# Zero products in six gaps of TensorE, in the two phases of an eight-layer kernel that run eight experts

## The chip, the cores and the metric

The kernel runs on all 8 cores of one Trainium2 chip. Each core works alone on one sequence of 512 tokens of 128 channels; all weights are read by every core. The time is that of the slowest core, in device microseconds (us), so an edit counts only as far as it moves the core that ends last.

## The reference, cut to what matters

Eight layers follow one another, each with a residual sum and a layer norm behind it: attention, experts, attention, a gated network, attention, experts, attention, experts. The change touches the first and the last of the three expert layers.

```
# layer 0, experts: top 2 of 8, hidden width 352 each, the coefficient multiplies x
m   = tokens of expert e
h   = silu((x*c_e) @ w1[e]) * ((x*c_e) @ w3[e])
out = sum over e of h @ w2[e]
# layer 3, experts: top 2 of 8, hidden width 512 each, the coefficient multiplies the output
h   = gelu_tanh(x @ w1[e].T + b1[e])
out = sum over e of c_e * (h @ w2[e].T + b2[e])
x   = layernorm(x + out)
```

All 8 experts are computed for all tokens, with a coefficient of zero where a token did not choose the expert.

## The kernel before, in words

Every phase is a block with one hand-written program for each engine; semaphores order them. Activations lie transposed (channels on the 128 partitions, 512 tokens along the free side). Each product in full precision is made of three TensorE products (lines 738, 739 and 740 of `product`): the high part of the weight by the high and by the low part of the data, and the low part of the weight by the high part of the data.

**The first experts' phase** (`experts0_phase`) cuts the 8 x 352 hidden rows into UNITS0 = 22 units of 128. TensorE's loop over k issues `first(k)` (gate and up, six products into two pairs of banks) and, LAG = 6 units behind, `second(k - 6)` (three products that add to `out_bank`). Ahead of some units `coefficient_rows` spreads the coefficients of the unit's experts over the partitions (two products of line 944). Between the two, VectorE multiplies gate and up by the coefficients (`scale`, lines 1099 and 1100), ScalarE takes the silu (line 1049), GpSimd multiplies (line 1071), ScalarE makes the high part (`hi_part`, line 1019) and VectorE the low part (`lo_part`, line 1104). `first(k)` waits for `scaled` of unit k - 2, `second(k)` for the low part of unit k. The first four units are multiplied before the coefficients are known; at k = 6 TensorE has issued all that it may and waits for VectorE. For k = 22 to 27 only `second` is left: this is the tail. Then VectorE adds the residual (`acc`, line 1141), TensorE turns it back (line 987), VectorE and GpSimd make the norm, VectorE and ScalarE write the rows, and the next attention phase begins with its transposes of `x_sb` (line 265).

**The last experts' phase** (`experts3_phase`) has 32 units of 128 rows, four to an expert, and the loop issues `first(k)` and `second(k - 4)`. The coefficients are multiplied at the end of an expert, by VectorE (`add_expert`, lines 1615 to 1620). At k = 10 TensorE waits for `base_read`: VectorE must have read the bias rows out of `c_bank` (line 1662) before the first `coefficient_rows` may write there. Behind the last `second`, VectorE adds the last expert (line 1620), TensorE turns the result back (line 1537), and the norm ends the kernel.

**Zero products.** `keep_clock_up` multiplies a tile of zeros (128x128 by 128x512, bf16) into a bank that is not in use. It stands in the kernel before at 27 places, among them 12 at k = 6 of the first experts' phase and 18 behind the transposes at its end. The clock that the throttle grants to TensorE is in the profile for every stretch: 1.00 is 2.4 GHz, 0.50 is 1.2 GHz.

Of the kernel before, what the change touches and what calls it, by code (L numbers as in the profile page):

```python
# [14 lines left out]
P = 128  # L15
# [54 lines left out]
def keep_clock_up(nc, bank, const, times):  # L70

    for _ in range(times):
        nc.tensor.matmul(bank, const["zeros"][:, 0:P], const["zeros"][:, :], start=True, stop=True)  # L73


def attention_phase(nc, semaphores, name, x_sb, cats, params, const, causal, alibi, pre_norm, residual, prefetch,
# [603 lines left out]
E8 = 8  # L680
HID0, UNITS0 = 352, E8 * 352 // P
# [162 lines left out]
def experts0_phase(nc, semaphores, x_sb, weights, const, small, I):  # L844
# [5 lines left out]
    with ctx:  # L850
# [6 lines left out]
        def sem(label):  # L857
            return semaphores.new(f"m0_{label}")
# [7 lines left out]
        _, views = in_weights(weights, I, MOE0)  # L866
        raw = views["m0_w"].rearrange("p (u c) -> p u c", u=UNITS0)
        kind_of, kinds = units_of_experts(HID0, UNITS0)
        KINDS = len(kinds)
# [22 lines left out]
        g_bank, u_bank, c_bank = ([pb(f"{n}_bank{i}") for i in range(2)] for n in "guc")  # L892
        misc, out_bank = pb("misc"), pb("out_bank")
# [9 lines left out]
        hid_psum, early_read, c_psum, c_ready = sem("hid_psum"), sem("early_read"), sem("c_psum"), sem("c_ready")  # L903
# [19 lines left out]
        @block.tensor  # L923
        def _(pe):
            def first(k):

                wait_weights(pe, k)
                if 2 <= k < EARLY + 2:
                    pe.wait_ge(early_read, min(k - 1, EARLY))
                elif k >= EARLY + 2:  # L930
                    pe.wait_ge(scaled, k - 1)
                for bank, at in ((g_bank, GATE), (u_bank, UP)):
                    m = product(nc, bank[k % 2][:, :], w_parts, x_parts, (slice(None), k % WRING, at),
                                (slice(None), slice(None)), True, True)
                m.then_inc(hid_psum, 1)

            def coefficient_rows(n):

                if n >= 2:
                    pe.wait_ge(c_ready, n - 1)  # L940
                if n == KINDS // 2:
                    pe.wait_ge(pick_ready, 2)
                for i, part in enumerate(coefT_parts):
                    m = nc.tensor.matmul(c_bank[n % 2][:, :], pick[:, n, :], part[:, :], start=(i == 0), stop=(i == 1))
                m.then_inc(c_psum, 1)

            def second(k):
                pe.wait_ge(hid_lo, k + 1)
                product(nc, out_bank[:, :], w_parts, hid[k % HRING], (slice(None), k % WRING, DOWN),
                        (slice(None), slice(None)), k == 0, k == UNITS0 - 1).then_inc(hid_used, 1)  # L950

            for t in range(NT):
                m = nc.tensor.transpose(misc[:, t * P:(t + 1) * P], x_sb[:, t, :], ident[:, :])
            m.then_inc(xT_psum, 1)
            keep_clock_up(nc, out_bank[:, :], const, 3)
            pe.wait_ge(*const["small_loaded"])
            pe.wait_ge(xT_ready, 1)
            for t in range(NT):
                m = nc.tensor.matmul(logits[:, t, :], xT[:, t * P:(t + 1) * P], router[:, :], start=True, stop=True)
            m.then_inc(logits_psum, 1)  # L960
            keep_clock_up(nc, out_bank[:, :], const, 2)
            pe.wait_ge(x_parts_ready, 1)
            for k in range(EARLY):
                first(k)

            pe.wait_ge(coef_ready, 1)
            for t in range(NT):
                m = nc.tensor.transpose(misc[0:E8, t * P:(t + 1) * P], coef[:, t, :], ident[:, :])
            m.then_inc(coefT_psum, 1)
            keep_clock_up(nc, out_bank[:, :], const, 10)  # L970
            pe.wait_ge(pick_ready, 1)
            pe.wait_ge(coefT_parts_ready, 1)
            ahead = 0
            for k in range(EARLY, UNITS0 + LAG):
                for _ in range(2):
                    if ahead < KINDS and first_unit[ahead] <= k + 1:
                        coefficient_rows(ahead)
                        ahead += 1
                if k == LAG:
                    keep_clock_up(nc, out_bank[:, :], const, 12)  # L980
                if k < UNITS0:
                    first(k)
                if k >= LAG:
                    second(k - LAG)
            pe.wait_ge(acc_ready, 1)
            for t in range(NT):
                nc.tensor.transpose(y_banks[t][:, 0:D], acc[:, t * P:(t + 1) * P], ident[:, :]).then_inc(y_psum, 1)
            pe.wait_ge(c_ready, KINDS)
            keep_clock_up(nc, c_bank[0][:, :], const, 18)

        @block.scalar
# [391 lines left out]
def experts3_phase(nc, semaphores, x_sb, weights, const, small, I, out, stored):  # L1383
# [4 lines left out]
    with ctx:  # L1388
# [12 lines left out]
        _, views = in_weights(weights, I, MOE3)  # L1401
# [18 lines left out]
        hid_bank, out_bank = [pb(f"hid_bank{i}") for i in range(4)], [pb(f"out_bank{i}") for i in range(2)]  # L1420
        misc, c_bank = pb("misc"), pb("c_bank")
# [46 lines left out]
        @block.tensor  # L1468
        def _(pe):
            def first(k):  # L1470

                e, i = k // HT3, k % HT3
                if k >= 4:
                    wait_hi(pe, k - 4)
                    pe.wait_ge(lo_ready, k - 3)
                if i == 0:
                    wait_weights(pe, e, 0)
                product(nc, hid_bank[k % 4][:, :], w1, x_parts, (slice(None), e % WRING, slice(i * P, (i + 1) * P)),
                        (slice(None), slice(None)), True, True).then_inc(hid_psum, 1)

            def second(k):
                e, i = k // HT3, k % HT3
                if i == 0 and e >= 2:
                    pe.wait_ge(out_read, e - 1)
                if i == 0:
                    wait_weights(pe, e, 1)
                wait_hi(pe, k)
                pe.wait_ge(lo_ready, k + 1)
                m = product(nc, out_bank[e % 2][:, :], w2, hid[e % 2][i], (slice(None), e % WRING, slice(i * D, (i + 1) * D)),
                            (slice(None), slice(None)), i == 0, i == HT3 - 1)  # L1490
                if i == HT3 - 1:
                    m.then_inc(out_psum, 1)

            def coefficient_rows(e):

                if e == 0:
                    pe.wait_ge(pick_ready, 1)
                    pe.wait_ge(coefT_parts_ready, 1)
                    pe.wait_ge(base_read, 1)
                else:  # L1500
                    pe.wait_ge(c_ready, e)
                if e < 2:
                    keep_clock_up(nc, c_bank[:, :], const, 2)
                for n, part in enumerate(coefT_parts):
                    m = nc.tensor.matmul(c_bank[:, :], pick[:, e, :], part[:, :], start=(n == 0), stop=(n == 1))  # L1505
                m.then_inc(c_psum, 1)

            for t in range(NT):
                m = nc.tensor.transpose(misc[:, t * P:(t + 1) * P], x_sb[:, t, :], ident[:, :])
            m.then_inc(xT_psum, 1)  # L1510
            keep_clock_up(nc, c_bank[:, :], const, 5)
            pe.wait_ge(xT_ready, 1)
            pe.wait_ge(*const["small_loaded"])
            for t in range(NT):
                m = nc.tensor.matmul(logits[:, t, :], xT[:, t * P:(t + 1) * P], router[:, :], start=True, stop=True)  # L1515
            m.then_inc(logits_psum, 1)
            keep_clock_up(nc, c_bank[:, :], const, 4)
            pe.wait_ge(x_parts_ready, 1)
            for k in range(UNITS + HT3):
                if k < UNITS:  # L1520
                    first(k)
                if k == 8:

                    pe.wait_ge(coef_ready, 1)
                    for t in range(NT):
                        m = nc.tensor.transpose(misc[0:E8, t * P:(t + 1) * P], coef[:, t, :], ident[:, :])
                    m.then_inc(coefT_psum, 1)
                if k == 9:
                    pe.wait_ge(coefT_ready, 1)
                    nc.tensor.matmul(c_bank[:, :], b2[:, :], coefT[:, :], start=True, stop=True).then_inc(base_psum, 1)  # L1530
                if k >= HT3:
                    second(k - HT3)
                if k >= 10 and (k % HT3 == 2 or k == 11):
                    coefficient_rows(0 if k == 10 else k // HT3 - 1)
            pe.wait_ge(acc_ready, 1)
            for t in range(NT):
                nc.tensor.transpose(hid_bank[t][:, 0:D], acc[:, t * P:(t + 1) * P], ident[:, :]).then_inc(y_psum, 1)
# [678 lines left out]
```

## Time and profile before

| | |
|---|---|
| median of 3 runs | 482.88 us (482.31 to 518.02) |
| profiled execution, its own time | 483.43 us |
| its span, slowest core (7) | 481.6 us |
| spans of the cores | 472.5 to 481.6 us |
| mean granted clock of the cores | 0.969 to 0.989 |
| TensorE busy, core 7 | 434.7 us (90%) |
| VectorE, ScalarE, GpSimd busy, core 7 | 291.3, 271.0, 163.9 us |

In the rows PE is TensorE, PEld its weight loads, DVE VectorE, ACT ScalarE, POOL GpSimd. The busy time of TensorE counts the modelled end of each product, so that overlapping products look longer than the distance at which they start; the text counts by starts. The run of 518.02 us was disturbed and is left out of comparisons. All cores run the same program; where their spans differ, the rows of one core show what the rows of another would be without some stretch.

### The profile page before, as it was taken

To read this page: it belongs to the slowest core of one execution; us is meant where nothing else is said; L and a number is where in the kernel's file an instruction comes from. 1 tells how busy PE (TensorE), PEld (TensorE's weight loads), DVE (VectorE), ACT (ScalarE), POOL (GpSimd) and SP (SyncE) were. 2 spreads that over 40 slices of the span, in tenths; PEclk is the share of its full clock that TensorE was granted. 3 is DMA by queue.
4 is the path that set the end of the run, shared out by engine and by line. 5 is a ranking of instruction groups with operands and counts; after the bars stand their busy time and mean duration, and the time that the engine had idled before them with its cause. 6 is when DMAs were issued, how large, how long until landed. Compare 5 with 4: busy or idle time off the path is not lost. (4 is left out here: it accounts for less than half of the span.)

```text
span 481.6 us, 8809 instructions; the slowest of 8 cores (472.5 to 481.6 us)
## 1 busy us (share of the span) xinstructions
PE 434.7 (90%) x2301; PEld 279.3 (58%) x2301; DVE 291.3 (60%) x637; ACT 271.0 (56%) x515; POOL 163.9 (34%) x209
## 2 busy tenths in 40 slices
PE   7899999896999989899889989998889989889992
PEld 2564553463666647767547745564576745547771
DVE  6588771459599846666154224666667625746675
ACT  1377667386566615766557332373477654835771
POOL 4200002159599402033425201263323343734400
PEclk9999999998799989999999999999999999978997
DMA  7438910000000007450000002000739000000000
GB/s 220 141 72 189 315 50 1 1 1 2 0 1 0 3 0 261 128 181 1 2 1 2 0 1 83 1 1 0 260 85 316 22 0 2 1 1 1 2 0 22
DMA packets 17206, 28.53 MB, mean 59 GB/s; under 512 B 2660, under 2 KB 14448, under 8 KB 16520
## 3 DMA queue, kind: packets, MB, share of 16 engines
q1 hardware_dynamic: 16724, 27.26, 18.8%
q10 hardware_dynamic: 436, 0.73, 0.6%
q8 instruction: 21, 0.34, 0.3%
q14 instruction: 25, 0.20, 0.1%
HBM read 15.92 MB, written 0.26 MB: 34 GB/s over the span
## 5 line engine op out<-in xcount | busy, mean ns | idle before, releaser
L650 DVE TENSOR_REDUCE a_maxima<-a_banks 128x1 f32<-128x512 f32 (+1 forms) x160 | 95.9, 633 | 35.5 <-PE a_banks L327 25.3
L503 ACT ACTIVATE a_probs<-a_banks 128x512 f32<-128x512 f32 (+2 forms) x160 | 82.2, 565 | 33.6 <-PE a_banks L347 31.7
L324 PE MATMUL a_banks<-a_k_maskT,a_qT 128*128 128x512 f32 (+1 forms) x160 | 68.4, 431 | 0.0
L347 PE MATMUL a_banks<-a_q_shiftT,a_k_maskT 128*128 128x512 f32 (+1 forms) x192 | 65.1, 376 | 3.2 <-ACT a_q_shiftT L497 3.0
L551 POOL TENSOR_SCALAR_AFFINE_SELECT a_probs<-a_probs 128x128 f32<-128x128 f32 (+1 forms) x84 | 27.4, 330 | 65.6 <-ACT a_probs L503 64.3
L324 PEld LDWEIGHTS a_banks<-a_k_maskT,a_qT 128*128 128x128 f32 x160 | 30.3, 190 | 22.6 <-issue 21.4
L365 PE MATMUL a_banks<-a_probs,v_heads 128*32 128x512 f32 (+3 forms) x384 | 39.0, 496 | 0.0
L347 PEld LDWEIGHTS a_banks<-a_q_shiftT,a_k_maskT 128*128 128x128 f32 x192 | 34.3, 190 | 8.2 <-issue 6.4
L73 PE MATMUL a_banks<-zeros 128*128 128x512 bf16 x137 | 35.3, 402 | 0.9 <-PEq L2139 0.8
L1658 DVE TENSOR_TENSOR m_hid_lo<-m_hid_bank,m_hid_hi 128x512 fp32r<-128x512 f32 x32 | 21.6, 688 | 20.5 <-ACT m_hid_hi L1549 13.9
L1071 POOL TENSOR_TENSOR m_up<-m_gate,m_up 128x512 f32<-128x512 f32 x21 | 29.6, 1413 | 8.6 <-ACT m_gate L1049 8.4
L1568 ACT ACTIVATE m_hid_bank<-m_hid_bank,m_b_sb 128x512 f32<-128x512 f32 x32 | 21.2, 665 | 15.8 <-PE m_hid_bank L740 15.8
L1063 POOL TENSOR_TENSOR m_w_lo<-weights,m_w_hi 128x384 fp32r<-128x384 f32 x20 | 25.8, 1295 | 9.5 <-ACT m_w_hi L996 9.5
L738 PE MATMUL m_out_bank<-m_hid_hi,m_w_hi 128*128 128x512 f32 x59 | 24.9, 423 | 2.8 <-DVE m_hid_lo L1104 1.8
L1019 ACT ACTIVATE m_hid_hi<-m_up 128x512 fp32r<-128x512 f32 x22 | 13.9, 632 | 20.1 <-PE m_out_bank L740 16.0
L740 PE MATMUL m_out_bank<-m_hid_hi,m_w_lo 128*128 128x512 f32 x59 | 24.0, 408 | 0.0
L739 PE MATMUL m_out_bank<-m_hid_lo,m_w_hi 128*128 128x512 f32 x59 | 23.9, 405 | 0.0
L327 PE MATMUL a_banks<-mask_qk_sb,ident_b_sb 128*128 128x128 f32 (+1 forms) x96 | 23.2, 242 | 0.0
L73 PEld LDWEIGHTS a_banks<-zeros 128*128 128x128 bf16 x137 | 13.6, 103 | 16.1 <-issue 5.6
L1601 POOL TENSOR_TENSOR m_w_lo<-weights,m_w_hi 128x512 fp32r<-128x512 f32 x15 | 20.0, 1336 | 7.1 <-ACT m_w_hi L1542 5.4
L1104 DVE TENSOR_TENSOR m_hid_lo<-m_up,m_hid_hi 128x512 fp32r<-128x512 f32 x22 | 21.7, 996 | 0.9 <-ACT m_hid_hi L1019 0.9
L636 DVE RECIPROCAL a_r_sum<-a_banks 128x16 f32<-128x16 f32 x12 | 3.1, 256 | 28.4 <-PE a_banks L265 28.4
(367 smaller groups left out, 955.4 us busy)
## 6 DMA issues: line engine op xcount, KB each, us to landing
a_k_maskT<-zeros SPq DMA_DIRECT2D x9, 1024.0 KB, 7.9
weights<-in_m_w SPq DMA_DIRECT2D x1, 4224.0 KB, 18.0
weights<-in_m_w SPq DMA_DIRECT2D x2, 2048.0 KB, 13.1
a_k_maskT<-a_kT SPq DMA_DIRECT2D x36, 64.0 KB, 2.0
weights<-in_f_h SPq DMA_DIRECT2D x2, 1024.0 KB, 9.7
weights<-in_m_w SPq DMA_DIRECT2D x1, 960.0 KB, 5.6
a_tables<-in_rope ACTq DMA_DIRECT2D x1, 512.0 KB
a_tables<-in_rope SPq DMA_DIRECT2D x1, 512.0 KB, 4.9
```

The source lines that it names most:

```text
L73: nc.tensor.matmul(bank, const["zeros"][:, 0:P], const["zeros"][:, :], start=True, stop=True)
L324: m = nc.tensor.matmul(out, qT[g][:, t * P:(t + 1) * P], k_maskT[g][:, j:j + heads, 0:k_len[t]], start=True, stop=not on_pe)
L347: m = nc.tensor.matmul(bank, k_maskT[g][:, j, kt * P:(kt + 1) * P], q_shiftT[pair % 2][:, S - lens[kt]:S], start=True, stop=not masked_on_ ...
L365: m = nc.tensor.matmul(banks[R * j:R * j + R, ACC, S - lens[kt]:S], v_heads[:, kt, g * HG + j, :], probs[:, n % RING, at:at + lens[kt]], s ...
L503: nc.scalar.activation(probs[:, n % RING, 0:width], banks[:, st_bank[n], 0:width], ACT.Exp, scale=exp_scale).then_inc(exp_done, 1)
L551: nc.gpsimd.affine_select(first, first, pattern=[[0, len(at)], [1, P]], compare_op=ALU.is_ge, fill=0.0, base=0, channel_multiplier=-1).the ...
L650: m = V.tensor_reduce(maxima[pair % 2][:, t, blocks[0][1] % 2:blocks[-1][1] % 2 + 1], bank[:, 0:len(blocks) * k_len[t]].rearrange("p (j k) ...
L738: nc.tensor.matmul(out, wh[at_w], xh[at_x], start=start, stop=False)
L739: nc.tensor.matmul(out, wh[at_w], xl[at_x], start=False, stop=False)
L740: return nc.tensor.matmul(out, wl[at_w], xh[at_x], start=False, stop=stop)
L1063: nc.gpsimd.tensor_tensor(w_parts[1][:, k % WRING, :], raw[:, k, :], w_parts[0][:, k % WRING, :], ALU.subtract).then_inc(w_lo_pool, 1)
L1071: nc.gpsimd.tensor_tensor(up[k % RING][:, :], gate[k % RING][:, :], up[k % RING][:, :], ALU.mult).then_inc(gated_done, 1)
```

## The change

A second helper adds zero products to a bank in which a sum is being gathered (neither started nor closed). In the first experts' phase the zero products at k = 6 become 30 instead of 12; each of the six iterations of the tail gets 4 ahead of its `second`; 4 more are issued into `c_bank` between the last `second` and the wait for `acc_ready`, for which the wait on `c_ready` moves ahead of them. The 18 behind the transposes stay. In the last experts' phase 10 are added at k = 10, between `second(6)` and the first `coefficient_rows`, into `out_bank[1]`, and 9 between the last `second` and the wait for `acc_ready`, behind a new wait on `c_ready`. No other engine's program changes.

```
+def keep_clock_up_adding(nc, bank, const, times):
+
+    for _ in range(times):
+        nc.tensor.matmul(bank, const["zeros"][:, 0:P], const["zeros"][:, :], start=False, stop=False)
...
                 if k == LAG:
-                    keep_clock_up(nc, out_bank[:, :], const, 12)
+                    keep_clock_up(nc, out_bank[:, :], const, 30)
+                if k >= UNITS0:
+                    keep_clock_up_adding(nc, out_bank[:, :], const, 4)
                 if k < UNITS0:
                     first(k)
                 if k >= LAG:
                     second(k - LAG)
+            pe.wait_ge(c_ready, KINDS)
+            keep_clock_up(nc, c_bank[0][:, :], const, 4)
             pe.wait_ge(acc_ready, 1)
             for t in range(NT):
                 nc.tensor.transpose(y_banks[t][:, 0:D], acc[:, t * P:(t + 1) * P], ident[:, :]).then_inc(y_psum, 1)
-            pe.wait_ge(c_ready, KINDS)
             keep_clock_up(nc, c_bank[0][:, :], const, 18)
...
                 if k >= HT3:
                     second(k - HT3)
+                if k == 10:
+                    keep_clock_up_adding(nc, out_bank[1][:, :], const, 10)
                 if k >= 10 and (k % HT3 == 2 or k == 11):
                     coefficient_rows(0 if k == 10 else k // HT3 - 1)
+            pe.wait_ge(c_ready, E8)
+            keep_clock_up(nc, c_bank[:, :], const, 9)
             pe.wait_ge(acc_ready, 1)
```

## Rows read from the trace of the kernel before

**Rows 1.** Spans and mean granted clock of three cores.

```profile
core 3: 474.4 us, clock 0.986
...
core 5: 472.5 us, clock 0.989
...
core 7: 481.6 us, clock 0.969
```

**Rows 2.** Core 7, phase boundaries: TensorE transposes by line, count, ns, first to last start.

```profile
L953 PE MATMUL m_misc<-ident_sb,x_sb x4: 272/272/302, 93.3 to 93.6; 128*128 128x128 f32 x4
...
L265 PE MATMUL a_banks<-ident_sb,a_qk_tmp x12: 272/273/300, 86.2 to 397.6; 128*128 128x128 f32 x12
L265 PE MATMUL a_banks<-ident_sb,x_sb x8: 272/272/303, 177.9 to 336.8; 128*128 128x128 f32 x8
```

**Rows 3.** Core 5, the same boundaries.

```profile
L953 PE MATMUL m_misc<-ident_sb,x_sb x4: 272/273/300, 91.6 to 91.9; 128*128 128x128 f32 x4
...
L265 PE MATMUL a_banks<-ident_sb,a_qk_tmp x12: 272/273/300, 84.4 to 392.0; 128*128 128x128 f32 x12
L265 PE MATMUL a_banks<-ident_sb,x_sb x8: 272/273/302, 172.3 to 331.2; 128*128 128x128 f32 x8
```

**Rows 4.** Core 7, stretches: length, busy PE, PEld, DVE, ACT, POOL; granted clock; DMA.

```profile
118.80:127.00 8.20, 8.20 (x18) 5.66 (x19) 4.35 (x7) 4.83 (x9) 5.84 (x4) 0.50 0.00 0
132.00:164.00 32.00, 32.00 (x127) 22.59 (x126) 29.68 (x38) 21.12 (x39) 29.10 (x23) 1.00 0.00 1
171.00:175.00 4.00, 3.64 (x11) 1.70 (x12) 2.55 (x14) 0.34 (x2) 1.01 (x1) 0.58 0.00 0
427.50:437.00 9.50, 9.49 (x20) 5.19 (x21) 3.91 (x6) 3.03 (x5) 3.72 (x4) 0.51 0.00 0
```

**Rows 5.** Core 5, stretches of the same program.

```profile
117.00:120.70 3.70, 3.63 (x9) 2.62 (x9) 3.08 (x6) 2.74 (x5) 3.59 (x3) 0.54 0.00 0
...
168.00:172.00 4.00, 3.97 (x19) 1.59 (x17) 2.54 (x13) 0.70 (x2) 1.01 (x1) 1.00 0.00 0
422.00:432.00 10.00, 9.23 (x35) 5.45 (x35) 5.34 (x9) 5.39 (x9) 3.74 (x4) 1.00 0.00 1
```

**Rows 6.** Core 7, timeline of TensorE at k = 6: start, us, what, [idle before].

```profile
111.72 2.76 PE L73 MATMUL m_out_bank<-zeros 128*128 128x512 bf16 x12
118.80 0.77 PE L738 MATMUL m_g_bank<-m_xT_hi,m_w_hi 128*128 128x512 f32 x1 [4.32 <-DVE m_up L1100]
```

**Rows 7.** Core 5, timeline of TensorE in the tail and behind it.

```profile
159.91 0.39 PE L738 MATMUL m_out_bank<-m_hid_hi,m_w_hi 128*128 128x512 f32 x1
...
160.37 0.40 PE L740 MATMUL m_out_bank<-m_hid_hi,m_w_lo 128*128 128x512 f32 x1
...
161.60 0.47 PE L738 MATMUL m_out_bank<-m_hid_hi,m_w_hi 128*128 128x512 f32 x1 [0.83 <-DVE m_hid_lo L1104]
...
165.58 0.47 PE L738 MATMUL m_out_bank<-m_hid_hi,m_w_hi 128*128 128x512 f32 x1 [0.95 <-DVE m_hid_lo L1104]
...
166.11 0.40 PE L740 MATMUL m_out_bank<-m_hid_hi,m_w_lo 128*128 128x512 f32 x1
...
167.46 0.41 PE L987 MATMUL m_g_bank<-ident_sb,m_gate 128*128 128x128 f32 x2 [0.94 <-DVE m_gate L1141]
...
167.92 4.05 PE L73 MATMUL m_c_bank<-zeros 128*128 128x512 bf16 x18
```

**Rows 8.** Core 7, the 18 zero products at the end of the phase.

```profile
172.03 5.53 PE L73 MATMUL m_c_bank<-zeros 128*128 128x512 bf16 x18
```

**Rows 9.** Core 7, timeline of the middle experts' phase: zero products, then a product.

```profile
323.56 1.04 PE L73 MATMUL m_out_bank<-zeros 128*128 128x512 bf16 x4
324.52 0.49 PE L1240 MATMUL m_u_bank<-m_coefT_hi,m_pick 8*128 8x512 f32 x1
```

**Rows 10.** Core 7, waits of TensorE from 404 to 482 us: total, times, longest.

```profile
PE m_c_bank L73 <- DVE m_misc L1662: 2.2, 1, 2.2
PE m_hid_bank L1537 <- DVE m_acc L1620: 2.1, 1, 2.1
```

More of the change, by code:

```diff
@@ L73, in keep_clock_up, with keep_clock_up_adding @@
         nc.tensor.matmul(bank, const["zeros"][:, 0:P], const["zeros"][:, :], start=True, stop=True)
+def keep_clock_up_adding(nc, bank, const, times):
+    for _ in range(times):
+        nc.tensor.matmul(bank, const["zeros"][:, 0:P], const["zeros"][:, :], start=False, stop=False)
 def attention_phase(nc, semaphores, name, x_sb, cats, params, const, causal, alibi, pre_norm, residual, prefetch,
@@ L979, in _ @@
                 if k == LAG:
-                    keep_clock_up(nc, out_bank[:, :], const, 12)
+                    keep_clock_up(nc, out_bank[:, :], const, 30)
+                if k >= UNITS0:
+                    keep_clock_up_adding(nc, out_bank[:, :], const, 4)
                 if k < UNITS0:
@@ L984, in _ @@
                     second(k - LAG)
+            pe.wait_ge(c_ready, KINDS)
+            keep_clock_up(nc, c_bank[0][:, :], const, 4)
             pe.wait_ge(acc_ready, 1)
@@ L987, in _ @@
                 nc.tensor.transpose(y_banks[t][:, 0:D], acc[:, t * P:(t + 1) * P], ident[:, :]).then_inc(y_psum, 1)
-            pe.wait_ge(c_ready, KINDS)
             keep_clock_up(nc, c_bank[0][:, :], const, 18)
@@ L1532, in _ @@
                     second(k - HT3)
+                if k == 10:
+                    keep_clock_up_adding(nc, out_bank[1][:, :], const, 10)
                 if k >= 10 and (k % HT3 == 2 or k == 11):
                     coefficient_rows(0 if k == 10 else k // HT3 - 1)
+            pe.wait_ge(c_ready, E8)
+            keep_clock_up(nc, c_bank[:, :], const, 9)
             pe.wait_ge(acc_ready, 1)
```

## The prediction

> **What bounds the kernel now.** I read the spans and the granted clock of the cores first, because the time is that of the slowest one. Core 7 needs 481.6 us at a mean clock of 0.969, core 5 only 472.5 us at 0.989 [rows 1]. Both run the same program, so the next view is where their paths part: the starts of the transposes at the phase boundaries. Core 7 enters the first experts' phase at 93.3 us, the next attention phase at 177.9, leaves the last attention phase at 397.6 and ends at 481.6: 93.3 + 84.6 + 219.7 + 84.0 [rows 1, 2]. Core 5 reads 91.6 + 80.7 + 219.7 + 80.5 [rows 1, 3]. The long middle is equal. What parts them is a late start of 1.7 us, which the change does not touch, and the two phases that it edits, 3.9 and 3.5 us.
>
> The third view, stretches with their granted clock, shows why. Core 7 has three stretches at 1.2 GHz in these phases: 118.8 to 127 (0.50), around 171 to 175 (0.58) and 427.5 to 437 (0.51) [rows 4]. Core 5 has one, 117.0 to 120.7 (0.54); at the end of the phase (168 to 172) and across the last phase's coefficient step (422 to 432) it stays at 1.00 [rows 5]. Ahead of each fall TensorE had idled: 4.3 us at k = 6 [rows 6], two waits of 0.8 and 0.95 us in the tail with 0.94 us behind it (core 5's rows show these waits, though there the clock held) [rows 7], and 2.2 us on `base_read` [rows 10]. Between 132 and 164 us TensorE is the bound: on core 7 it is busy 32.00 of 32 us, VectorE 29.68 and GpSimd 29.10 [rows 4]. So what TensorE loses early in this phase is not caught up; core 5 is the kernel with two falls absent and the first one short.
>
> **The change part by part, on core 7.**
>
> *Units of account.* At full clock 18 zero products take 4.05 us [rows 7] and 4 take 1.04 [rows 9]; both sums hold one modelled end, so 14 more cost 3.01, or 0.215 us each from start to start. Full products start 0.23 us apart: 159.91 to 160.37 is two of them [rows 7].
>
> *30 instead of 12 at k = 6.* The 12 start at 111.72; 30 x 0.215 = 6.5 us lets them end at 118.2. TensorE's next product starts at 118.80, released by VectorE's `scale` [rows 6]. So the 18 extra ones lie wholly beside that wait and cost nothing, with 0.6 us to spare; without that cover each would cost 0.215. What they give is the clock: in 118.8 to 127.0, 18 products start in 8.2 us [rows 4]; at 0.23 each, and some 0.2 for the step into and out of the coefficient rows, they need 4.3, so 3.9 us are saved. Core 5 loses in the same way about 3.7 - 9 x 0.23 = 1.6, less a wait, 1.5 [rows 5]. The difference, 2.4, is what the boundaries show: 3.9 less the 1.7 of the next part is 2.2. I take 3.7 for core 7: the loss carried to the end of the phase nearly whole between 1.5 and 3.9. What is next late when TensorE runs ahead is GpSimd (multiply and weight split) and VectorE; if they stop the last 1.5, the gain is 2.2. Both ends stay.
>
> *The end of the phase.* The 18 zero products behind the transposes take 5.53 us on core 7 and 4.05 on core 5 [rows 7, 8], and the next phase's transposes stand behind them on TensorE, so this is on the path; from their start to the next phase it is 177.9 - 172.03 = 5.9 against 172.3 - 167.92 = 4.4 [rows 2, 3, 7, 8]. That is 1.5 us; with 0.2 for the four transposes ahead of them, which ran in the same half-clock stretch, the gain is 1.7 us if the clock holds.
>
> *Four in each of six tail iterations.* This is the cost. 24 x 0.215 = 5.2 us of zero products go into a stretch whose `second`s stand in order on TensorE. Before, its 18 products run from 159.91 to 166.11 + 0.23, 6.4 us [rows 7]; at 0.23 they need 4.1, and the rest is two waits for low parts (0.83 and 0.95 from the modelled ends). After, 18 x 0.23 + 5.2 = 9.3 us with no wait left, as the low parts are then long ready: 2.9 us later. The step from zeros to a full product may cost more: in the middle experts' phase four of them take 323.56 to 324.52 = 0.96 instead of 0.86 [rows 9], and a product behind such a change can give another 0.1. Six times 0.2 makes the upper end 4.1. I take 3.5, the middle, because the row nearest to it is followed by a product of another shape. Could it be below 2.9? Only if the low parts came later than in these rows, and the zeros lay beside waits.
>
> *Four ahead of the residual's wait.* 4 x 0.215 = 0.86 us lie within the wait of 0.94 for `acc` [rows 7], and the bank they write is not the one VectorE reads. Moving the `c_ready` wait is free: the last coefficient rows were read units before. Zero; up to 0.2 if the cover is short.
>
> *Ten at k = 10 of the last phase.* 10 x 0.215 = 2.2 us beside a wait of 2.2 [rows 10]: 0 to 0.2 us of cost. They give the half-clock stretch of 9.5 us back: 20 products [rows 4] that at 0.23 would need 4 us less, some of which falls to VectorE's waits. The boundaries tell what is left: 84.0 against 80.5 on core 5, 3.5 us [rows 1 to 3].
>
> *Nine behind the last `second`.* 1.9 us beside a wait of 2.1 [rows 10]. The new `c_ready` wait stands on TensorE behind all products, and ScalarE's last coefficient rows come before VectorE can begin the last sum, so it delays nothing that ends late. Zero.
>
> **Sum:** -3.7 - 1.7 + 3.5 - 3.5 = -5.4 us. The span becomes 93.3 + 82.7 + 219.7 + 80.5 = 476.2; the profiled execution has 483.43 - 481.6 = 1.83 us around it, so 478.0. It was 0.55 above the median of the runs; on the median the forecast is 482.88 - 5.4 = 477.5 us. Cores 3 and 5, whose mean clock says that they lack the later falls [rows 1], gain some 1.5 to 2 in the first part and pay 3.5: they get slower, to about 476 and 474.5, level with core 7 at most.
>
> **The rivals.**
>
> 1. *The first gain does not carry.* GpSimd is busy 29.10 of 32 us [rows 4]; if it sets the pace once TensorE runs 1.5 us earlier than on core 5, 1.5 is lost again: 479.0. Against it: on core 5, with TensorE 2.2 us ahead of core 7, the pace of the phase was kept. Chance 0.10.
>
> 2. *A fall stays on the slowest core.* The falls do not come on every core, so a shifted program can meet one elsewhere: one left at the end of the phase costs 1.7 (479.2), one in the last phase 3.5 (481.0). For it: core 5 held its clock through the very waits that made core 7 fall, so the place of a fall is not set by the program alone. Against it: after the change none of the three places is idle for more than some 0.6 us. Chance 0.10.
>
> 3. *Slower: the zeros do not hold the clock, and are paid at half of it.* If the fall at the tail comes in spite of them, 18 products and 24 zeros start 0.43 apart instead of 0.23 and 0.215 (18 products in 8.2 us are 0.46 with their steps and waits [rows 4], twice 0.215 is 0.43): 18 x 0.2 + 24 x 0.215 = 8.8 us more, 486.3. It decides once the half-clock part of the tail exceeds 5.4 / 8.8, about six tenths of it. Against it: cores keep 1.00 through 18 zero products behind a phase [rows 5]. Chance 0.03.
>
> 4. *Denser work is granted less.* The change fills some 10 us of the tail and the gaps ahead of it on all cores at once. If the grant fell in that filled tail to the 0.50 that the rows know, the price is that of rival 3, 486.3. But a stretch of 32 us filled to 32.00 was granted 1.00 [rows 4]. Chance 0.01. The Trainium skill ("TensorE: Matmul & The Clock Gate", Part 1) speaks for this rival: it states that a die on which three or more cores run dense matmuls is taken to 13/16 of the clock by a limit on peak current, operands of zeros excepted. By that figure 10 us of tail would cost an estimated 10 x 3/13 = 2.3 us more; the trace of this case does not agree, as said.
>
> 5. *The zeros cost nothing in the tail.* If the low parts come so late that all 24 lie beside waits, 3.5 us fall away: 474.0. Against it: [rows 7] show only 2.1 us of waits there. Chance 0.03.
>
> **How the numbers follow.** The forecast has 0.73. Its own range is 475.5 to 479: the tail by 0.6 either way, the first gain from 3.9 down to 3.0, the late start of core 7 up to 1.7 shorter in another execution (core 5's 91.6 for 93.3). Rivals 1 and 2 reach to 481.0; rivals 3 to 5 are left out. So the range is 475.2 to 480.7. A time under 473.2 would be faster by over 2%, which is about what a measurement of this kernel can tell from no change; only a free tail with an early start gets there: 0.03. Over 492.5 is slower by over 2%; rivals 3 and 4 with a second fall: 0.01. Within 2%: 0.96.
>
> **What would show it.** On the slowest core the granted clock should be 1.00 in all of 110 to 175 us and from 404 to 470. Step 1 is right if the product behind the 30 zeros still waits for `scale`, 0.2 to 0.6 us. The tail is right if its 18 products take 9.3 to 10.5 us with no wait for low parts; the first experts' phase then takes some 82.7 us from its first transpose to the next phase's, on every core, and the last phase 80.5. Cores 3 and 5 should end later than before, and all spans lie closer together, apart by the start alone. I am wrong if any core shows 0.50 inside these phases, if the products of the units wait for GpSimd's weights or VectorE's banks between 119 and 160 us, or if the tail is shorter than 9 us.

## The result, and the profile after

The changed kernel takes **477.11 us** (median of 4 runs, 475.93 to 477.4), the kernel before 482.38 beside it: a ratio of 0.9883 (95% interval 0.986 to 0.9906). The forecast was 477.5 us, within 2%. All medians here and below are of undisturbed executions.

The profiled execution takes 477.37 us, of which the slowest core's span is 475.5, so 1.87 us lie around it (1.83 before). The first view is again the cores' spans with their mean granted clock; it answers [rows 1].

```profile
core 3: 474.5 us, clock 0.995
...
core 5: 475.5 us, clock 0.996
...
core 7: 473.3 us, clock 0.998
```

No core is under 0.995 now, and the slowest is core 5, which with core 1 was the fastest before. All eight spans lie between 472.9 and 475.5, and what is left between them is the time at which a core enters the first experts' phase. The boundaries of core 5 (line, operation, count, ns, first to last start; L959 enters the first experts' phase, L271 is the attention's transposes) answer [rows 2, 3]:

```profile
L959 PE MATMUL m_misc<-ident_sb,x_sb x4: 272/272/302, 93.4 to 93.7; 128*128 128x128 f32 x4
...
L271 PE MATMUL a_banks<-ident_sb,a_qk_tmp x12: 272/273/303, 86.2 to 395.0; 128*128 128x128 f32 x12
...
L271 PE MATMUL a_banks<-ident_sb,x_sb x8: 272/273/301, 175.5 to 334.4; 128*128 128x128 f32 x8
```

That is 93.4 + 82.1 + 219.5 + 80.5 us. Before, core 7 started as late and read 93.3 + 84.6 + 219.7 + 84.0 [rows 2]: 2.5 us came from the first experts' phase, 3.5 from the last, 0.2 from the middle. The same view on the other cores gives 82.1 to 82.2, 219.4 to 219.6 and 80.4 to 80.5 on each of them; before, the first phase lay between 80.7 and 84.8 and the last at 80.4 or 84.0. The stretches of core 5 (length, busy PE, PEld, DVE, ACT, POOL with instructions, granted clock, DMA) answer [rows 4, 5]:

```profile
118.80:127.00 8.20, 8.13 (x32) 5.69 (x33) 7.40 (x11) 6.74 (x13) 6.93 (x5) 1.00 0.00 0
132.00:164.00 32.00, 32.00 (x131) 21.78 (x129) 29.95 (x40) 21.72 (x38) 26.54 (x20) 1.00 0.00 1
171.00:175.00 4.00, 4.00 (x21) 1.78 (x19) 2.68 (x13) 0.70 (x2) 1.01 (x1) 1.00 0.00 0
427.50:437.00 9.50, 8.78 (x35) 5.72 (x34) 6.03 (x9) 5.61 (x11) 4.09 (x5) 1.00 0.00 1
```

In the three stretches that core 7 ran at 1.2 GHz the clock is 1.00, and the same 8.2 us behind k = 6 hold 32 products instead of 18. Last the timeline of TensorE on core 5 (start, length, operation, [idle before it <- what ended that]): at k = 6, the first and last steps of the tail, the end of the phase, and the coefficient step and the end of the last phase. It answers [rows 6 to 8]:

```profile
111.78 6.65 PE L73 MATMUL m_out_bank<-zeros 128*128 128x512 bf16 x30
118.87 0.47 PE L744 MATMUL m_g_bank<-m_xT_hi,m_w_hi 128*128 128x512 f32 x1 [0.44 <-DVE m_up L1109]
...
160.15 1.04 PE L79 MATMUL m_out_bank<-zeros 128*128 128x512 bf16 x4
160.84 0.58 PE L744 MATMUL m_out_bank<-m_hid_hi,m_w_hi 128*128 128x512 f32 x1
161.26 0.39 PE L745 MATMUL m_out_bank<-m_hid_lo,m_w_hi 128*128 128x512 f32 x1
161.48 0.40 PE L746 MATMUL m_out_bank<-m_hid_hi,m_w_lo 128*128 128x512 f32 x1
161.72 1.04 PE L79 MATMUL m_out_bank<-zeros 128*128 128x512 bf16 x4
...
169.31 0.40 PE L746 MATMUL m_out_bank<-m_hid_hi,m_w_lo 128*128 128x512 f32 x1
169.55 1.04 PE L73 MATMUL m_c_bank<-zeros 128*128 128x512 bf16 x4
170.66 0.41 PE L997 MATMUL m_g_bank<-ident_sb,m_gate 128*128 128x128 f32 x2
...
171.12 4.05 PE L73 MATMUL m_c_bank<-zeros 128*128 128x512 bf16 x18
175.47 0.63 PE L271 MATMUL a_banks<-ident_sb,x_sb 128*128 128x128 f32 x4 [0.30 <-PEq L856]
...
422.64 2.33 PE L79 MATMUL m_out_bank<-zeros 128*128 128x512 bf16 x10
...
466.40 2.10 PE L73 MATMUL m_c_bank<-zeros 128*128 128x512 bf16 x9
468.50 0.63 PE L1550 MATMUL m_hid_bank<-ident_sb,m_acc 128*128 128x128 f32 x4
```

The 30 zero products end in time: the next product still waits 0.44 us for VectorE's `scale`. The tail has no wait left, each of its steps takes 161.72 - 160.15 = 1.57 us. The two waits of [rows 10] are filled by the 10 and the 9. The waits of TensorE in the last phase (us in total, times, longest) no longer name either of them:

```profile
PE m_hid_bank L744 <- DVE m_hid_lo L1671: 1.9, 2, 1.3
PE m_out_bank L744 <- DVE m_weighted L1628: 0.7, 1, 0.7
PE m_misc L1535 <- DVE m_coef L814: 0.4, 1, 0.4
PE m_out_bank L744 <- DVE m_hid_lo L1671: 0.2, 1, 0.2
```

Before and after thus agree with the story of the prediction: three falls gone, one cost paid in the tail. Which zero products brought that, and whether the cost had to be paid, the two traces can't say, as everything changed at once. The experiments take the change apart.

### The profile page after: what moved, and what is told of

It reads as the page before. It is cut to its first block and busy times, and to the rows that moved or that the text cites. A ratio compares the mean times of both kernels' runs of the same rounds, so it can differ in the third digit from the quotient of the medians.

```text
span 475.5 us, 8940 instructions; the slowest of 8 cores (472.9 to 475.5 us)
## 1 busy us (share of the span) xinstructions
PE 438.7 (92%) x2366; PEld 279.3 (59%) x2366; DVE 291.2 (61%) x637; ACT 270.8 (57%) x515; POOL 164.8 (35%) x209
## 5 line engine op out<-in xcount | busy, mean ns | idle before, releaser
L509 ACT ACTIVATE a_probs<-a_banks 128x512 f32<-128x512 f32 (+2 forms) x160 | 82.1, 564 | 33.5 <-PE a_banks L353 31.6
```

The source lines that it names most:

```text
L509: nc.scalar.activation(probs[:, n % RING, 0:width], banks[:, st_bank[n], 0:width], ACT.Exp, scale=exp_scale).then_inc(exp_done, 1)
```

## The experiments

The theory was: each of the three falls is brought on by the wait ahead of it, the zeros in that wait remove it, and the tail's zeros cost their own length. The rivals: a fall early in the kernel brings on the later ones, so that one edit does the work of all; or the tail's zeros aren't needed.

The profiled executions give one summary: the length of the two phases on the eight cores, in us, from the same boundaries as above.

| kernel | zeros at k=6 | tail | ahead of the residual | k=10 | first experts' phase | last phase |
|---|---|---|---|---|---|---|
| before | 12 | 0 | 0 | 0 | 80.7 to 84.8 | 80.4 to 80.5 on 3, 84.0 to 84.1 on 5 |
| 30 at k=6 alone | 30 | 0 | 0 | 0 | 79.1 on 6, 80.8 on 2 | 80.6 to 84.2 |
| last phase alone | 12 | 0 | 0 | 10 | 80.6 to 84.9 | 80.3 to 80.5 |
| tail alone | 12 | 24 | 4 | 0 | 83.6 to 85.2 | 80.4 to 84.2 |
| after | 30 | 24 | 4 | 10 | 82.1 to 82.2 | 80.4 to 80.5 |
| without the 24 | 30 | 0 | 4 | 10 | 79.1 to 79.2 | 80.4 to 80.5 |
| two waits only | 30 | 8 | 4 | 10 | 79.1 to 79.2 | 80.4 to 80.6 |
| without 24 and 4 | 30 | 0 | 0 | 10 | 79.1 on 6, 80.8 on 2 | 80.4 to 80.6 |

### 30 zero products at k = 6 alone

```
-                    keep_clock_up(nc, out_bank[:, :], const, 12)
+                    keep_clock_up(nc, out_bank[:, :], const, 30)
```

> The kernel before with one edit: 30 zero products instead of 12 at k = 6 of the first experts' phase. Theory (each place falls and is held by itself): the stretch at 0.50 behind k = 6 is gone on every core and is worth 1.5 to 3.7 us there; the falls at the end of that phase (1.7 us) and at the last phase's coefficient step (3.5 us) still come, on some cores and not on others. Slowest core with both of them: 93.3 + 80.9 + 219.6 + 84.0 = 477.8, a time of 479.7, ratio about 0.994. Rival (the first fall brings on the later ones): no core shows 0.50 behind 130 us, the phase takes 79.2 us and the last one 80.5, a time near 474.5, ratio 0.983.

Measured: 479.5 us, ratio 0.9952 (0.9937 to 0.9967). The fall at k = 6 is gone on all eight cores. The other two are not: cores 5 and 7 fall at the end of the phase, and in the last phase six of eight lose clock, five of them 3.3 us or more. Core 7 in two stretches, the end of the phase and the 8.2 us behind k = 6:

```profile
167.00:171.00 4.00, 3.86 (x12) 1.95 (x13) 2.48 (x13) 0.44 (x2) 1.01 (x1) 0.57 0.00 0
118.80:127.00 8.20, 8.20 (x34) 5.69 (x33) 7.35 (x11) 6.55 (x14) 6.97 (x5) 1.00 0.00 0
```

So an early fall isn't needed for the later ones; each place needs its own filler. Whether an early fall makes a later one likelier stays open: by the granted clock the end of the phase fell on 5 of 8 cores before and on 4 of 8 in the kernel with the last phase alone, which both still fall at k = 6, and on 2 of 8 here, which are few cores to judge by. The size of the end's fall can be read here without the rest: 80.8 - 79.1 = 1.7 us.

### The last phase alone

```
                 if k >= HT3:
                     second(k - HT3)
+                if k == 10:
+                    keep_clock_up_adding(nc, out_bank[1][:, :], const, 10)
```

> The kernel before with one edit: the 10 zero products at k = 10 of the last experts' phase. Theory: the last phase takes 80.5 us on every core instead of 84.0 on those that fell; the first experts' phase stays at 80.7 to 84.8. Slowest core 93.3 + 84.6 + 219.6 + 80.5 = 478.0, time 479.9, ratio 0.993 to 0.994. Rival (the change gains in the last phase by the nine zeros at its end, or by arriving there earlier): the stretch at 0.50 behind the coefficient step stays on some cores and the ratio is 1.000.

Measured: 478.1 us, ratio 0.9924 (0.9909 to 0.9939), a little better than expected. The last phase is 80.3 to 80.5 us on all eight cores, and the first experts' phase keeps its spread. Ten zero products beside a wait of 2.2 us are the part of the change that gains most by itself.

### The tail alone

```
+                if k >= UNITS0:
+                    keep_clock_up_adding(nc, out_bank[:, :], const, 4)
                 ...
+            pe.wait_ge(c_ready, KINDS)
+            keep_clock_up(nc, c_bank[0][:, :], const, 4)
             pe.wait_ge(acc_ready, 1)
```

> The kernel before with the tail of the first experts' phase alone: four zero products in each of its six iterations and four ahead of the residual's wait. Theory (the 24 cost 2.9 us on every core and give 1.7 back only where the clock had fallen at the end of the phase): on cores with a fall there before, 1.2 us slower; the slowest core 93.3 + 85.8 + 219.6 + 84.0 = 482.7, time 484.5, ratio 1.002 to 1.004. Rival (the tail's zeros pay for themselves): ratio 0.997 or less, as 1.7 us are won and nothing lost.

Measured: 482.3 us, ratio 1.0004 (0.9989 to 1.0019). The end of the phase stays at 1.00 on every core, and the phase is 83.6 to 85.2 us: none of it shorter than 83.6, where the kernel before had cores at 80.7. The time doesn't move: the 3 us that the tail costs and the 1.7 that the kept clock gives nearly cancel. By these two numbers it should be 1.3 us slower, a ratio of 1.0027, which is outside the interval. Part of the gap can be read: the fall at k = 6 costs at most 3.1 us here (85.2 - 82.1, on cores 0 and 1, which start early and keep the clock in the last phase), and 2.1 on cores 5 and 7, which end last; on core 7 of the kernel before it was 3.8 (84.6 - 79.1 - 1.7). The time is that of whichever core meets most at once, not the sum of the largest losses. Why no core here lost 3.8 at k = 6 is open.

### The whole change without the tail's 24

```
-                if k >= UNITS0:
-                    keep_clock_up_adding(nc, out_bank[:, :], const, 4)
```

> The changed kernel without the 24 zero products of the tail (the four ahead of the residual's wait, the 30, the 10 and the 9 stay). Theory: the phase loses the 2.9 us of zeros on every core, 79.2 us where the clock holds, and where it falls at the end of the phase 80.9; the slowest core then 93.4 + 80.9 + 219.5 + 80.5 = 474.3, time 476.1, ratio to the kernel before 0.986. Rival 1 (the four ahead of the residual's wait are enough): 1.00 on all cores to 176 us, span 472.6, time 474.4, ratio 0.983. Rival 2 (the tail's waits cost the clock and the whole gain with it): the products of the tail run at 0.50 too, time 478 or more, ratio 0.990 or more.

Measured: 474.3 us, ratio 0.9849 (0.9829 to 0.9868). The theory, which let the falls at the end come back, missed; its rival was right. The first experts' phase is 79.1 to 79.2 us on every core of the profiled execution. In the two others the longest span is 472.6 us, where a core that starts late and falls at the end of the phase ends at 473.1 to 474.0 (the kernel without the four, below); the mean clock of a core alone doesn't tell this, as such a core shows 0.994 there and cores here go down to 0.994 as well. The six kernels below that keep the four, with none of the 24 or only eight of them, agree: in the profiled execution of each the phase differs by 0.1 us at most between the eight cores. The tail and the end of core 7:

```profile
165.65 0.47 PE L744 MATMUL m_out_bank<-m_hid_hi,m_w_hi 128*128 128x512 f32 x1 [0.95 <-DVE m_hid_lo L1111]
...
166.42 1.04 PE L73 MATMUL m_c_bank<-zeros 128*128 128x512 bf16 x4
167.53 0.41 PE L995 MATMUL m_g_bank<-ident_sb,m_gate 128*128 128x128 f32 x2
...
167.99 4.05 PE L73 MATMUL m_c_bank<-zeros 128*128 128x512 bf16 x18
172.34 0.63 PE L271 MATMUL a_banks<-ident_sb,x_sb 128*128 128x128 f32 x4 [0.30 <-PEq L856]
```

Both waits for low parts are back (0.95 here, 0.84 ahead of it), TensorE idles through them, and the 18 zero products behind still take 4.05 us, the length at full clock [rows 7]. So the 24 cost 82.1 - 79.1 = 3.0 us and hold nothing that the four don't hold. They cost less than 24 x 0.215 = 5.2 because part of them lies in those two waits.

### Zeros in the two waits only

```
-                if k >= UNITS0:
+                if k in (UNITS0 + 1, UNITS0 + 5):
                     keep_clock_up_adding(nc, out_bank[:, :], const, 4)
```

> The changed kernel with four zero products at k = 23 and four at k = 27 of the tail, and none in the other four iterations. These are the two iterations whose second waits for a low part (1.0 and 1.1 us from the last issue). Theory (a zero product costs its 0.215 us only where no wait covers it): 0.86 us fits into either wait, the first experts' phase takes 79.1 to 79.3 us as without any, span 470.1 on cores that start early and 472.2 on late ones, ratio 0.985. Rival (a zero product in the tail costs its distance wherever it stands): 8 x 0.215 = 1.7, the phase takes 80.8 us, ratio 0.988.

Measured: 474.2 us, ratio 0.9836 (0.9809 to 0.9862): the same as without any. Core 0, the second of the two places:

```profile
164.27 1.04 PE L79 MATMUL m_out_bank<-zeros 128*128 128x512 bf16 x4
165.38 0.47 PE L744 MATMUL m_out_bank<-m_hid_hi,m_w_hi 128*128 128x512 f32 x1
```

Four zero products take the place of a wait of 0.95 us and the product behind them starts when it did. These eight are free; the 3.0 us are paid for the other sixteen, which stand where TensorE doesn't wait.

### Without the 24 and without the four

```
             pe.wait_ge(c_ready, KINDS)
-            keep_clock_up(nc, c_bank[0][:, :], const, 4)
             pe.wait_ge(acc_ready, 1)
```

(the edit of the kernel without the 24, less this line as well)

> The kernel without the tail's 24 and also without the four zero products ahead of the residual's wait. Theory (the four are what holds the clock at the end of the phase, since it fell on 2 of 8 cores with the 30 alone): the fall at the end is back on one to four of 8 cores, the phase takes 80.8 us there and 79.1 elsewhere, time 475 to 476.2, ratio 0.985 to 0.989, with some cores at a mean clock of 0.991 or below. Rival (the four do nothing; the end fell only because of the stretch at 0.50 or by chance): no core of any execution under 0.994, time 474.4, ratio 0.985.

Measured: 475.5 us (five runs, 475.43 to 475.88), ratio 0.9864 (0.9846 to 0.9883), 1.2 us behind the one with the four and 1.3 behind the one with zeros in the two waits (474.2, on the same chip). The phase is 80.8 us on cores 1 and 4, and 79.1 on the six others. Core 1, from the last wait of the tail on, and a stretch of it:

```profile
165.33 0.47 PE L744 MATMUL m_out_bank<-m_hid_hi,m_w_hi 128*128 128x512 f32 x1 [0.95 <-DVE m_hid_lo L1110]
...
167.22 0.55 PE L994 MATMUL m_g_bank<-ident_sb,m_gate 128*128 128x128 f32 x2 [0.94 <-DVE m_gate L1147]
...
167.99 5.42 PE L73 MATMUL m_c_bank<-zeros 128*128 128x512 bf16 x18
173.71 0.63 PE L271 MATMUL a_banks<-ident_sb,x_sb 128*128 128x128 f32 x4 [0.30 <-PEq L856]
```

```profile
167.00:171.00 4.00, 3.78 (x12) 1.90 (x13) 2.51 (x14) 0.40 (x2) 1.01 (x1) 0.57 0.00 0
```

The transposes and the 18 zero products run at the lower clock again, 5.42 us for 4.05. One wait of 0.94 us, the last of three close together, is what parts a kernel that falls on some cores from one that fell on none; four zero products in it are the whole cure. Whether four in either of the two other waits would do as well, no run shows.

### 44 instead of 30 at k = 6

```
-                    keep_clock_up(nc, out_bank[:, :], const, 30)
+                    keep_clock_up(nc, out_bank[:, :], const, 44)
```

(in the kernel without the 24, one execution)

> The kernel without the tail's 24, and with 44 zero products at k = 6 in place of 30. Theory: 44 x 0.215 = 9.5 us end 2.4 to 2.5 us behind the release by VectorE's scale, and TensorE is the bound from there on, so all of it is lost: the phase takes 81.5 to 81.7 us instead of 79.1, time near 477. Rival (TensorE has slack against GpSimd or VectorE in the units behind): the phase takes less than 80.8 us.

Measured: 474.83 us, under the 477 expected, in an execution in which no core entered the phase later than 91.4 us; the phase is 81.4 to 81.5 us on all cores, 2.3 to 2.4 longer and just under the 81.5 to 81.7 of the theory. Core 5:

```profile
109.83 9.67 PE L73 MATMUL m_out_bank<-zeros 128*128 128x512 bf16 x44
119.15 0.58 PE L744 MATMUL m_g_bank<-m_xT_hi,m_w_hi 128*128 128x512 f32 x1
```

The wait for `scale` is gone, TensorE comes late by itself. The 14 more are 14 x 0.215 = 3.0 us; less the 0.44 that were left of the wait it would be 2.6, and 2.3 to 2.4 is paid to the end of the phase. So 30 fit the gap with little to spare.

### Fewer zero products at the kernel's start

```
-                keep_clock_up(nc, banks[:, IDLE_BANK, :], const, 17)
+                keep_clock_up(nc, banks[:, IDLE_BANK, :], const, 8)
```

(in the kernel without the 24)

> The kernel without the tail's 24, and with 8 zero products instead of 17 ahead of the first transposes of the whole kernel. Those 17 take 4.05 us at full clock and up to 6.5 at half of it, and on cores whose clock rises late the transposes stand behind them: these cores enter the first experts' phase 2 us later. Theory (the zeros themselves make the late start): all cores enter it at 91.0 to 91.4 us, the slowest span is 470.5, time 472.4, ratio 0.980 to 0.981. Rival (the clock makes it: with fewer zeros the clock rises later and the projections behind run at half of it): the entry stays between 91 and 93.3 us or comes later, ratio 0.985 or more.

Measured: 473.6 us, ratio 0.9822 (0.9788 to 0.9855), between the two, and no clear gain over the 474.1 to 474.3 us with 17. What it was after: a core enters the first experts' phase at 90.9 us or up to 2.5 later, and the slowest core is nearly always a late one. In the kernel without the 24, run a second time below, core 1 (early) and core 2 (late) part at these rows, the first fence core 1, the second core 2 (at full clock the 17 take 3.83 us; the 4.05 of the expectation is the length of 18):

```profile
5.61 3.83 PE L73 MATMUL a_banks<-zeros 128*128 128x512 bf16 x17 [0.58 <-PEq L2150]
```

```profile
5.90 6.38 PE L73 MATMUL a_banks<-zeros 128*128 128x512 bf16 x17 [0.88 <-PEq L2150]
```

The first attention's transposes stand behind these 17. With eight instead, they no longer do, but core 1 is late all the same (it enters at 93.0). Its rows, and under them the same product on core 0, which enters at 90.8:

```profile
10.21 0.63 PE L271 MATMUL a_banks<-ident_sb,a_x_plus_bias 128*128 128x128 f32 x4 [2.21 <-DVE a_x_plus_bias L576]
...
11.85 3.47 PE L387 MATMUL a_banks<-a_w_qkv,a_xT 128*128 128x256 f32 x8 [0.38 <-ACT a_xT L451]
```

```profile
11.35 1.97 PE L387 MATMUL a_banks<-a_w_qkv,a_xT 128*128 128x256 f32 x8 [0.37 <-ACT a_xT L451]
```

```profile
11.00:14.00 3.00, 2.62 (x9) 1.79 (x7) 1.03 (x5) 0.71 (x1) 0.00 (x0) 0.69 1.07 347
```

The last fence is core 1's stretch from 11 to 14 us. The nine that were taken away left 2.2 us of idle time on both cores, and on core 1 the clock then fell under the first real products (3.47 us for 1.97, granted 0.69), while core 0 stayed at 1.00. On core 1 the lateness moved from the filler to the work; it was not removed.

### Eight instead of four in the tail

```
-                    keep_clock_up_adding(nc, out_bank[:, :], const, 4)
+                    keep_clock_up_adding(nc, out_bank[:, :], const, 8)
```

(in the changed kernel, one execution)

> The changed kernel with eight zero products in each of the tail's six iterations instead of four. Its question is what one zero product costs in the tail once a wait is covered. If the zeros stand in TensorE's own row and the waits are already filled by four, each of the 24 further ones costs its 0.215 us at full clock: the phase of the first experts goes from 82.1 to 87.3 us on every core, and the kernel from 477 to about 482.3 us. If instead the second four fall into idle time that is still left in the tail (0.9 us each at the waits at k=23 and k=27), the phase grows by 3.4 to 4.5 us only, and the kernel stands at 480.4 to 481.5 us.

Measured: 481.58 us; the phase is 87.2 on one core and 87.3 on seven, 5.2 us over the 82.1 of four: 24 x 0.215 = 5.2. Core 5, two steps of the tail:

```profile
160.59 1.90 PE L79 MATMUL m_out_bank<-zeros 128*128 128x512 bf16 x8
...
163.03 1.90 PE L79 MATMUL m_out_bank<-zeros 128*128 128x512 bf16 x8
```

A step is 2.44 us for 1.57 with four: 0.87 / 4 = 0.217 for each zero product.

### Without the nine at the end

```
             pe.wait_ge(c_ready, E8)
-            keep_clock_up(nc, c_bank[:, :], const, 9)
             pe.wait_ge(acc_ready, 1)
```

(in the kernel without the 24, one execution)

> The changed kernel without the tail's 24 zero products and without the nine ahead of the last turn back. The prediction has the nine at nothing: the last phase stays at 80.4 to 80.6 us on every core and the kernel at 474 to 474.8 us. The rival is that the granted clock falls in the wait ahead of the last transposes and these and the store's work are slower: the last phase 80.9 us or more on some cores with a stretch under 1.00 at its end; the kernel 474.8 to 475.5 us.

Measured: 473.95 us, the last phase 80.4 to 80.7. The clock does fall without them: the last transposes take 1.08 or 1.09 us on six cores, 0.63 on two, and from 463 to 464 us core 5 was granted 0.50. Core 5 of this kernel and, in the second fence, of the kernel without the 24, which has the nine:

```profile
462.86 1.09 PE L1547 MATMUL m_hid_bank<-ident_sb,m_acc 128*128 128x128 f32 x4 [2.09 <-DVE m_acc L1630]
```

```profile
462.88 0.63 PE L1548 MATMUL m_hid_bank<-ident_sb,m_acc 128*128 128x128 f32 x4
```

So the rival has the clock right and the price wrong: only four transposes come behind it, VectorE starts on the first of their banks before the last is written, and the end moves by 0.2 us (80.6 for 80.4 on core 5). A fall costs what stands on TensorE behind it. Nor does this wait of 2.1 us always bring it: in the kernel with the last phase alone, which lacks the nine too, the last transposes take 0.63 to 0.65 us on seven cores and 1.06 on one.

### 15 instead of 18 at three phase ends, and the kernel without the 24 again

```
-            keep_clock_up(nc, c_bank[0][:, :], const, 18)
+            keep_clock_up(nc, c_bank[0][:, :], const, 15)
```

(in the kernel without the 24; likewise at the ends of the gated network's phase and of the second experts' phase)

> The changed kernel without the tail's 24 zero products, and with 15 instead of 18 zero products at the three turns from one phase to the next where the last of them ends after x is ready (the two expert phases and the feedforward phase; x is ready 0.8 us before the next transposes there, and 0.4 us before them at the other turns). If zero products past the end of a wait cost what the tail's do, each of the three turns gives back 0.4 us: the phase of the first experts 78.7 us, the middle 218.6 us, the kernel about 473.1 us (ratio 0.981 against the kernel before). If the turn is set by something else that starts the next phase, nothing moves: 79.1 and 219.5 us, 474.3 us. If three fewer lose the clock, a fall shows at the start of a phase and the time is over 475 us.

> The changed kernel without the tail's 24 zero products once more, beside the one with 15 at three turns, on the same chip. As measured before: 474.3 us, ratio 0.983 to 0.985 against the kernel before, phase of the first experts 79.1 us on every core and no stretch under a granted clock of 1.00 in the two phases. If its clock held only by chance in the first runs, some core shows a phase of 80.8 us and the time is 475.5 us or more.

Measured side by side: 472.6 us with 15 (471.29 to 472.79), ratio 0.9812 (0.9772 to 0.9851), and 474.1 with 18 (472.46 to 474.37), ratio 0.9838 (0.979 to 0.9886); so the 474.3 of before repeats. The phase is 78.6 to 78.7 for 79.1 to 79.2, the middle 218.5 to 218.7 for 219.4 to 219.6: 0.4 and 0.9, as expected. Core 5 at the end of the first experts' phase:

```profile
166.10 3.40 PE L73 MATMUL m_c_bank<-zeros 128*128 128x512 bf16 x15
170.01 0.63 PE L271 MATMUL a_banks<-ident_sb,x_sb 128*128 128x128 f32 x4 [0.50 <-PEq L856]
```

From the start of the zeros to the next transposes it is 3.91 us now, 4.35 with 18 (167.99 to 172.34 above). The last three stood past the point at which x was ready. This kernel is the best of the study. By its phases it is 82.1 - 78.7 + 219.5 - 218.6 = 4.3 us ahead of the changed one; the medians differ by 4.5, but come from different chips, and by the ratios to the kernel before on the same chip it is some 3.4.

## Why the prediction was right, and where it missed

The time came within 0.4 us (477.11 for 477.5), which is closer than the sum was. On the slowest core of each profile, which both enter the first experts' phase at 93.3 to 93.4, the stretch from there to the end shrank from 388.3 to 382.1 us, by 6.2 where the sum had 5.4. Luck hid part of this: the profiled execution of the kernel before was 0.55 us above its median, that of the changed one only 0.26. Step by step on these two cores:

- **30 at k = 6: -3.7 predicted, -3.71 measured.** From the product behind the zeros to the first of the tail it was 44.99 us on core 7 before (118.80 to 163.79) and is 41.28 (118.87 to 160.15). The wait for `scale` is 0.44, within the 0.2 to 0.6 foreseen. Rival 1, that GpSimd eats the gain, fell: GpSimd is 26.54 of 32 us busy and TensorE 32.00.
- **The end of the phase: -1.7 predicted, -1.68 measured** (from the tail's last product to the next phase 7.84 us on core 7 before, 6.16 after; alone 80.8 - 79.1 = 1.7).
- **The 24 in the tail: +3.5 predicted, +2.93 measured.** This is the step that missed. The 18 products ran 6.23 us from the first start to the last on core 7 before and the same steps, zeros included, take 9.16 after (160.15 to 169.31). It is the lower bound, 2.9, where I took the middle of 2.9 and 4.1: the upper end rested on a row of the middle experts' phase in which the product behind the zeros has another shape [rows 9], and the twelve changes of kind in this tail cost nothing of their own (four zeros and three products, 4 x 0.215 + 3 x 0.23 = 1.55, measured 1.57). The tail with eight says the same, at 0.217 a piece.
- **Ten at k = 10: -3.5 predicted, -3.5 measured** (84.0 to 80.5), on each of the five cores that had fallen there, and by itself in the kernel with the last phase alone.
- **The nine and the four: nothing predicted.** For the cost that holds: 170.66 - 169.31 = 1.35 us from the last product to the turn back, as before (167.46 - 166.11) [rows 7]. As for what they give, it is not so: in the kernels without the 24, the end is some 0.2 us later on six of eight cores without the nine, and the four carry the whole 1.7 of the step before.
- **The middle gave 0.2 us that the sum didn't have** (219.7 to 219.5). It isn't in the kernel with the last phase alone (219.7 to 220.0) and is there on most cores of each kernel with an edit of the first experts' phase. Most of it lies in the last attention phase (60.5 to 60.7 us for 60.7 to 60.8); its cause is open.

Of the remaining rivals none came: no core shows a stretch under 1.00 between 110 and 180 us or from 404 to 466. On rival 4 the rows are clear: from 132 to 164 us all eight cores have TensorE busy 31.93 to 32.00 us, and each was granted 1.00. The Trainium skill ("TensorE: Matmul & The Clock Gate", Part 1) would have 13/16 there; this trace does not agree. That cores without the two later falls would lose held in sign and was too large, as the tail's zeros were priced too high: core 5 from its entry on takes 382.1 us (82.1 + 219.5 + 80.5) where it took 380.9 [rows 3], 1.2 more for the foreseen 2, and core 3 takes 382.0 for 381.3, 0.7 more for 1.6.

What the prediction did not ask is the most useful result. It priced the tail's zeros as the fare for a kept clock and had a rival in which they cost nothing, but none in which they do nothing. Its own rows had the evidence: the waits to be filled were 0.83, 0.95 and 0.94 us [rows 7], three places, and the change put zeros in seven, four of them where TensorE never waits. Three of the 4.3 us by which the best kernel here is ahead were there.

## What to carry to other kernels

Put filler into a wait that a row of the profile shows and cut it to end before the wait does: there it cost nothing (30 at k = 6, 10 at k = 10, four ahead of the residual), while outside a wait, or past its end, it cost what the wait didn't cover (24 in the tail 3.0 us of their 5.2, the next 24 all of it; 14 more at k = 6 2.3 to 2.4 of 3.0; three at a phase end 0.4 of 0.6). When several fillers arrive in one change, take them out one at a time and count on all cores how often the clock still falls, for a fall that shows on two of eight cores sets the time of the kernel and is easily missed on the one core that one reads. And weigh a fall by the TensorE work behind it: the same lower clock cost 3.5 us ahead of a dense phase and 0.2 ahead of four transposes.

## What the runs showed of the hardware that was not expected

- A wait of 0.94 us behind two others of some 0.9 brings the clock down on some cores and not on others of the same execution (2 of 8 without the four, with 5.42 us for the zeros behind it instead of 4.05), and filling just the last of the three kept it up on all. The wait of 2.2 us in the last phase, too, did it on some cores only: six of eight in the kernel with 30 at k = 6 alone.
- Zero products hold the clock as well as work does: through 30 of them and 0.44 us of wait every core stayed at 1.00. Their distance at full clock, 0.215 to 0.217 us for 512 columns, agrees with the 215.7 ns from start to start that the Trainium skill ("TensorE: Matmul & The Clock Gate", Part 1, "Wait — 56ns, not 53.3ns?") gives for back-to-back products of 512 columns at 2.4 GHz.
- At the start of the kernel 17 zero products took 3.83 us on some cores and up to 6.38 on others while the granted clock of that stretch is shown as 1.00 on both; the seven ahead of them took 3.15 us on both, where eight took 1.89 in the kernel with eight. By this spacing the products ran at about half speed there, which the clock column of the first microseconds doesn't show; that it was the clock is argued, not shown. This late start, up to 2.5 us, is what still parts the cores: each of the last two kernels has one execution in which all spans lie within 0.6 us, and these took 471.29 and 472.46 us, 1.1 to 1.9 us under their others.
